# Last layer of a four-layer kernel: half 0's feed-forward moved behind half 1's front and softmaxes, banks by stage, groups of four, two and two tiles

**Trace summary.** The page is one execution under the profiler, slowest core; times in us unless marked ns, Lnnn a source line. Parts: engine busy times, 40 slices in busy tenths (PEclk is TensorE's granted clock), DMA queues, the critical chain, the costliest instruction groups (busy, mean ns, idle before and its releaser), DMA issues.

```text
span 259.1 us, 5219 instructions
## 1 busy us (share of the span) xinstructions
PE 194.4 (75%) x1746; PEld 164.6 (64%) x1746; DVE 112.4 (43%) x382; ACT 113.5 (44%) x319; POOL 116.8 (45%) x151
## 2 busy tenths in 40 slices
PE   1699799984999203999999895998746778345775
PEld 1568477654668102999989794997734767233664
DVE  1450655575561450263500329821299845036431
ACT  1356311320302120465556565299722754961533
POOL 4000222243117184079777898999645443311220
PEclk9999999996875755699999999799995799955699
DMA  6999999899002317999779948920120000000001
GB/s 182 210 376 403 404 374 324 295 323 343 8 0 67 136 43 218 390 378 355 266 229 251 377 168 260 342 77 30 41 84 3 0 14 10 10 10 3 1 13 30
DMA packets 29580, 45.64 MB, mean 176 GB/s; under 512 B 3306, under 2 KB 12266, under 8 KB 29298
## 3 DMA queue, kind: packets, MB, share of 16 engines
q1 hardware_dynamic: 26146, 41.30, 46.8%
q0 software_dynamic: 1472, 3.03, 3.2%
q10 hardware_dynamic: 1936, 0.99, 2.4%
HBM read 40.76 MB, written 4.54 MB: 175 GB/s over the span
## 4 chain that ended last, share of the span: by engine, by line
PE 48%; DVE 15%; ACT 13%; POOL 9%; issue 8%; DMA 6%; POOLq 0%; SPq 0%; DVEq 0%; ACTq 0%
PE bank L1242 44%; POOL y_rows L468 3%; ACT hid L651 3%; ACT kx L677 2%; DMA early<-in_early 2%; DVE sc L1118 2%; DMA y_rows<-eo,back_u 1%; PE bank L1311 1%; DVE smax L1122 1%; ACT vb L688 1%; ACT ffn_h L715 1%; POOL xg_rows L456 1%; DVE rows_tm L1090 1%; POOL sums L435 1%; DMA xg<-xg_rows 1%
## 5 line engine op out<-in xcount | busy, mean ns | idle before, releaser
L651 ACT ACTIVATE hid<-bank,b_col 128x128 f32<-128x128 f32 x120 | 34.2, 369 | 26.1 <-PE bank L1242 25.9
L468 POOL DMA_INDIRECT y_rows<-eo,back_u x30 | 29.7, 990 | 19.4 <-ACT eo L660 12.7
L1242 PE MATMUL bank<-l_w,hid 128*128 128x128 f32 x240 | 33.2, 282 | 6.3 <-DVE eo L1084 3.5
L1242 PE MATMUL bank<-xg_t,l_w 128*128 128x128 f32 x240 | 34.5, 292 | 1.4 <-ACT xg_t L640 1.4
L1242 PEld LDWEIGHTS bank<-l_w,hid 128*128 128x128 f32 x240 | 29.8, 195 | 7.7 <-ACT hid L651 3.8
L1242 PEld LDWEIGHTS bank<-xg_t,l_w 128*128 128x128 f32 x240 | 31.4, 205 | 2.3 <-ACT xg_t L640 2.0
L434 POOL TENSOR_SCALAR veps<-stat 128x1 f32<-128x1 f32 x16 | 3.5, 221 | 62.0 <-DVE stat L868 62.0
L1242 PE MATMUL bank<-early 128*128 128x128 f32 x154 | 26.8, 321 | 5.5 <-DMA early<-in_early 5.5
L1242 PEld LDWEIGHTS bank<-early 128*128 128x128 f32 x154 | 23.5, 229 | 11.6 <-issue 6.1
L604 ACT ACTIVATE gel<-bank 128x512 f32<-128x512 f32 x8 | 4.8, 595 | 37.9 <-PE bank L1242 37.9
L456 POOL DMA_INDIRECT xg_rows<-hfx,place_u x16 | 16.1, 1008 | 4.7 <-issue 4.7
(11 more groups left out here) (214 smaller groups left out, 407.8 us busy)
## 6 DMA issues: line engine op xcount, KB each, us to landing
l_w<-in_w SPq DMA_DIRECT2D x60, 256.0 KB, 3.9
l_w<-in_wi SPq DMA_DIRECT2D x32, 256.0 KB, 5.2
l_w<-in_wo SPq DMA_DIRECT2D x32, 256.0 KB, 5.9
bias<-in_fside SPq DMA_DIRECT2D x1, 2048.0 KB, 10.8
xg<-xg_rows SPq DMA_DIRECT2D x2, 709.5 KB, 6.7
late<-in_late SPq DMA_DIRECT2D x1, 1026.0 KB, 9.1
yk<-y_rows SPq DMA_DIRECT2D x8, 128.0 KB, 2.3
xg_rows<-xg ACTq DMA_DIRECT2D x1, 967.5 KB, 14.8
```

The costliest lines, as they stand in the source:

```text
L468: pool.indirect_dma_start(y_d[hv][:, :], bass.IndirectOffsetOnAxis(ap=back_u[:, hv, k:k + 1], axis=0), eo[:, g % EO, :], None).then_inc(d_ ...
L651: act.activation(hid[:, g % HID, w], bank[HID_BANK[g % 2]][:, w], ACT.Relu, bias=b1_col[:, hv, c, k:k + 1]).then_inc(relu_ready, 1)
L1242: return pe.matmul(out, lhsT, rhs, start=start, stop=stop)
```

**Timings so far.**

| what | before |
|---|---|
| median of 3 runs | 263.65 us (263.55 to 263.95) |
| the profiled execution, its own time | 260.92 us |
| its span | 259.1 us |
| TensorE busy | 194.4 us (75%) |
| VectorE busy | 112.4 us (43%) |
| ScalarE busy | 113.5 us (44%) |
| GpSimd busy | 116.8 us (45%) |
| mean granted clock of TensorE | 0.867 |

**Computes.**

```python
def _L3_cond_ref(src, src_mask, timestep, attention_bias, W_ada, b_ada, Wq, ...):
    ...
    x = _ln(src) * (1.0 + scale) + shift
    q, k, v = ...                                   # 16 heads of 8, within a sample of 32 tokens
    scores = jnp.einsum('bhqd,bhkd->bhqk', q / math.sqrt(HEAD_DIM), k)
    scores = scores + attention_bias
    scores = jnp.where(src_mask, -jnp.inf, scores.astype(jnp.float32))
    probs = jax.nn.softmax(scores, axis=-1)
    ctx = jnp.einsum('bhqk,bhkd->bhqd', probs, v)
    x = x + (ctx @ Wo + bo)
    h = _ln(x) * g2 + beta2
    ff = _gelu2(h @ W1 + b1) @ W2 + b2              # 128 -> 512 -> 128
    return x + ff
```

**Change tried.** The queues of the last layer are written in another order, and the banks are dealt out by stage instead of by tile. Scores use two banks in turn; each waits until the bias of the score before the last has been added (`score_read`). Projection, context turn and norm turn of all tiles use banks 6 and 7 in turn; the context turn of tile t waits for `h4_ready` of tile t - 2. The feed-forward runs in groups of tiles 0 to 3, 4 and 5, 6 and 7, in `FFN`; its up matmuls have 512 or 256 moving columns and its GELUs are as wide. `ffn_h` lies where the experts' buffers were. Bias addition and maxima are two functions. The core of the diff:

```diff
 VW = 36
+FFN = ((0, 4, 1), (4, 2, 2), (6, 2, 2))
 K2 = LO + E
...
         ctx_t = sb("ctx_t", [P, 2, P])
-        h_t = sb("h_t", [P, 2, P])
-        ffn_h = sb("ffn_h", [P, 2, C, P])
         sc = sb("sc", [P, 4, J * P])
...
         vb = [place("vb0", [P, BH, HG, VW]), vb1]
+        place = region(region_m, region_h)
+        h_t = place("h_t", [P, N])
+        ffn_wide, ffn_narrow = place("ffn_wide", [P, C, 4 * P]), place("ffn_narrow", [P, C, 2 * P])
+        ffn_h = (ffn_wide, ffn_narrow, ffn_wide)
...
         HID_BANK, XG_BANK, Y_BANK = (0, 1), 5, (4, 2)
-        W_BO_BANK, N3_BANK, QK_BANK, V_BANK = 3, (6, 2), (7, 7, 3, 3, 5, 5, 5, 5), (6, 2)
-        SCORE_BANK, CTX_BANK, F1_BANK = (7, 3, 1, 2, 6, 7, 3, 1), 0, (4, 4, 4, 4, 4, 5, 4, 5)
-        X4_BANK = (6, 7, 3, 1, 2, 6, 7, 3)
-        TURN_COLS, F2_COLS = slice(2 * P, 3 * P), slice(3 * P, 4 * P)
+        W_BO_BANK, N3_BANK, QK_BANK, V_BANK = 3, (6, 6, 6, 6, 2, 1, 2, 1), (7, 7, 3, 3, 2, 1, 2, 1), (6, 2)
+        SCORE_BANK, CTX_BANK, X4_BANK = (3, 5), 0, (6, 7)
+        F1_BANK, F2_BANK = (4, 1), (3, 5, 3)
+        TURN_COLS = slice(2 * P, 3 * P)
...
             returned(1)
-            for t in range(T):
-                sp.wait_ge(out_ready, t + 1)
-                sp.dma_start(out_d[:, t:t + 1, :], out_tm[:, t:t + 1, :]).then_inc(d_out, 16)
-            sp.wait_ge(d_out, 16 * T)
+            for i, (t, n, _) in enumerate(FFN):
+                sp.wait_ge(out_ready, i + 1)
+                sp.dma_start(out_d[:, t:t + n, :], out_tm[:, t:t + n, :]).then_inc(d_out, 16)
+            sp.wait_ge(d_out, 16 * len(FFN))
...
                     act.wait_ge(x4_done, t - 1)
-                act.activation(ctx_t[:, t % 2, :], bank[X4_BANK[t]][:, TURN_COLS], ACT.Identity,
+                act.activation(ctx_t[:, t % 2, :], bank[X4_BANK[t % 2]][:, TURN_COLS], ACT.Identity,
                                bias=qkv_bias[:, 2:3]).then_inc(ctx_t_ready, 1)
...
                 act.wait_ge(n4_done, t + 1)
-                if t >= 2:
-                    act.wait_ge(f1_done, t - 1)
-                act.activation(h_t[:, t % 2, :], bank[X4_BANK[t]][:, TURN_COLS], ACT.Identity,
+                act.activation(h_t[:, t * P:(t + 1) * P], bank[X4_BANK[t % 2]][:, TURN_COLS], ACT.Identity,
                                scale=col("g2"), bias=col("beta2")).then_inc(h4_ready, 1)
-            def ffn_gelu(t):
-                act.wait_ge(f1_done, t + 1)
-                if t >= 2:
-                    act.wait_ge(f2_done, t - 1)
-                for c in range(C):
-                    act.activation(ffn_h[:, t % 2, c, :], bank[F1_BANK[t]][:, c * P:(c + 1) * P], ACT.Gelu_apprx_sigmoid,
-                                   bias=col("ffn_b1", c)).then_inc(ffn_ready, 1)
+            def ffn_gelu(i, piece):
+                _, n, chunks = FFN[i]
+                act.wait_ge(f1_done, (0, 4, 6)[i] + piece + 1)
+                if i == 2:
+                    act.wait_ge(f2_done, 1)
+                for k in range(chunks):
+                    c = piece * chunks + k
+                    act.activation(ffn_h[i][:, c, 0:n * P], bank[F1_BANK[piece % 2]][:, k * n * P:(k + 1) * n * P],
+                                   ACT.Gelu_apprx_sigmoid, bias=col("ffn_b1", c)).then_inc(ffn_ready, 1)
...
                 dve.wait_ge(nt3_done, t + 1 if t >= 4 else 4)
-                link(dve.tensor_tensor(out, by_sample(bank[N3_BANK[t // 4]][:, at:at + P]), per_sample(affine[:, 2, b0:b1]),
+                link(dve.tensor_tensor(out, by_sample(bank[N3_BANK[t]][:, at:at + P]), per_sample(affine[:, 2, b0:b1]),
                                        ALU.mult))
...
-            def scores(t):
+            def add_bias(t):
...
                 dve.wait_ge(score_done, t + 1)
-                then(dve.tensor_tensor(sc[:, t % 4, :].rearrange("p (b g s) -> p b g s", b=J, g=HG),
-                                       bank[SCORE_BANK[t]][:, :].rearrange("p (b g s) -> p b g s", b=J, g=HG),
-                                       bias[:, t // 4, :, i:i + J, :].rearrange("p g b s -> p b g s"), ALU.add),
-                     score_read, t + 1)
+                dve.tensor_tensor(sc[:, t % 4, :].rearrange("p (b g s) -> p b g s", b=J, g=HG),
+                                  bank[SCORE_BANK[t % 2]][:, :].rearrange("p (b g s) -> p b g s", b=J, g=HG),
+                                  bias[:, t // 4, :, i:i + J, :].rearrange("p g b s -> p b g s"), ALU.add)\
+                    .then_inc(score_read, 1)
+            def maxima(t):
+                dve.wait_ge(score_read, t + 1)
                 dve.tensor_reduce(smax[:, t, :], by_sample(sc[:, t % 4, :]), AX.X, ALU.max).then_inc(smax_ready, 1)
...
                 dve.wait_ge(x4_done, t + 1)
-                link(dve.bn_stats(stat4[:, t % 4, 0:6], bank[X4_BANK[t]][:, 0:P]))
+                link(dve.bn_stats(stat4[:, t % 4, 0:6], bank[X4_BANK[t % 2]][:, 0:P]))
                 dve.bn_aggr(stat4[:, t % 4, 6:8], stat4[:, t % 4, 0:6]).then_inc(var4_ready, 1)
...
                 dve.wait_ge(rstd4_ready, t + 1)
-                dve.tensor_scalar(nrm_tm[:, t, :], bank[X4_BANK[t]][:, 0:P], stat4[:, t % 4, 6:7], rstd4[:, t % 4:t % 4 + 1],
+                dve.tensor_scalar(nrm_tm[:, t, :], bank[X4_BANK[t % 2]][:, 0:P], stat4[:, t % 4, 6:7], rstd4[:, t % 4:t % 4 + 1],
                                   ALU.subtract, ALU.mult).then_inc(n4_ready, 1)
...
                     dve.wait_ge(score_read, 4)
-                then(dve.tensor_tensor(out_tm[:, t, :], bank[X4_BANK[t]][:, 0:P], lt("b2"), ALU.add), x4_kept, t + 1)
-            def result(t):
-                x = out_tm[:, t, :]
-                dve.wait_ge(f2_done, t + 1)
-                dve.tensor_tensor(x, x, bank[X4_BANK[t]][:, F2_COLS], ALU.add).then_inc(out_ready, 1)
+                then(dve.tensor_tensor(out_tm[:, t, :], bank[X4_BANK[t % 2]][:, 0:P], lt("b2"), ALU.add), x4_kept, t + 1)
+            def result(i):
+                t, n, _ = FFN[i]
+                rows = out_tm[:, t:t + n, :]
+                dve.wait_ge(f2_done, i + 1)
+                dve.tensor_tensor(rows, rows, by_tile(bank[F2_BANK[i]][:, 0:n * P]), ALU.add).then_inc(out_ready, 1)
...
                 elif t == 4:
-                    pe.wait_ge(score_read, 4)
-                elif t > 4:
-                    pe.wait_ge(x3_ready, t)
+                    pe.wait_ge(eo1_ready, SLOT_BLOCKS)
+                elif t == 5:
+                    pe.wait_ge(relu_ready, C * NBLK)
+                elif t > 5:
+                    pe.wait_ge(k_ready, t - 1)
                 pe.wait_ge(n3_ready, t + 1)
                 at = t * P if t < 4 else 0
-                pe.transpose(bank[N3_BANK[t // 4]][:, at:at + P], nrm_tm[:, t, :], ident).then_inc(nt3_done, 1)
+                pe.transpose(bank[N3_BANK[t]][:, at:at + P], nrm_tm[:, t, :], ident).then_inc(nt3_done, 1)
...
                     pe.wait_ge(qkv_bias_ready, 1)
-                elif t == 4:
-                    pe.wait_ge(xg_t_ready, 2 * GROUPS)
-                elif t > 4:
-                    pe.wait_ge(k_ready, t)
-                at = t % 2 * 2 * P
+                at = t % 2 * 2 * P if t < 4 else 2 * P
                 o, rows = bank[QK_BANK[t]], x3_t[:, t * P:(t + 1) * P]
...
                 pe.wait_ge(x3_ready, 4 * hv + 4)
+                if hv:
+                    pe.wait_ge(k_ready, 7)
                 for i in range(4):
...
-                o = bank[SCORE_BANK[t]]
+                o = bank[SCORE_BANK[t % 2]]
                 pe.wait_ge(qx_ready, t + 1)
-                pe.wait_ge(k_ready, max(t + 1, 2 * t + 2 if t < 2 else 0))
-                if t == 2:
-                    pe.wait_ge(relu_ready, C * NBLK)
-                elif t == 3:
-                    pe.wait_ge(eo1_ready, SLOT_BLOCKS)
-                elif t >= 4:
-                    pe.wait_ge(out_ready, t - 3)
+                pe.wait_ge(k_ready, max(t + 1, 4))
+                if t == 1:
+                    pe.wait_ge(xg_t_ready, 2 * GROUPS)
+                elif t >= 2:
+                    pe.wait_ge(score_read, t - 1)
                 for j in range(J):
...
                     pe.wait_ge(ctx_div, t)
+                else:
+                    pe.wait_ge(relu_ready, C * NBLK)
                 for hg in range(HG):
...
                     pe.wait_ge(v_ready, H4 * J)
-                elif t < 4:
-                    pe.wait_ge(score_read, t)
-                elif t == 4:
-                    pe.wait_ge(v_ready, 2 * H4 * J)
+                elif t == 1:
+                    pe.wait_ge(k_ready, 2)
                 else:
-                    pe.wait_ge(score_read, t)
-                pe.transpose(bank[X4_BANK[t]][:, TURN_COLS], ctx_tm[:, t % 2, :], ident).then_inc(ctx_turned, 1)
+                    pe.wait_ge(h4_ready, t - 1)
+                pe.transpose(bank[X4_BANK[t % 2]][:, TURN_COLS], ctx_tm[:, t % 2, :], ident).then_inc(ctx_turned, 1)
...
                 pe.wait_ge(ctx_t_ready, t + 1)
-                o = bank[X4_BANK[t]][:, 0:P]
```

(233 more changed lines are left out.)

11 lines of the change are left out of this document (5 added, 6 removed).

**Forecast.** No engine is full from about 185 us on; queue order sets the time, half 1's scores waiting for half 0's feed-forward. Terms -7.65 -1.3 -1.5 -1 +1.5 +1.2 give about -8.7 us: 255.0 us, between 250.0 and 260.0.

**After the run.** Change in run time: -4.9%.

| what | before | after |
|---|---|---|
| median | 263.6 us (261.8 to 263.95, 4 runs) | 252.41 us (249.19 to 253.31, 4 runs) |
| ratio, 95% interval | | 0.9513 (0.9405 to 0.9621) |
| profiled execution, its own time and its span | 260.92 us, 259.1 us | 249.19 us, 247.4 us |
| first bias addition of the last layer | 186.83 us | 183.88 us |
| from there to the end of the span (below: the stretch) | 72.3 us | 63.5 us |

A forecast was written before the change was run, and what follows sets the result against it.

The forecast's parts named there:

- first term: Before the scores of tile 5: TensorE's idle wait of 7.65 us for half 0's results counted as gone, of the chain.
- One table load of 1.28 us off the path: Last layer: one of the two table loads of 1.28 us goes off the path, -1.3 us in the sum.
- 1.5 us gained and 1.5 us lost by the clock: TensorE work at full instead of half clock gains 1.5 us; thinner work in half 1's front loses 1.5 us.
- 1 us for wider GELUs, 16 instead of 32: Feed-forward on ScalarE: 32 GELUs of 368 ns become 16 wider ones, a gain of 1 us.
- 1.2 us lost because the last two tiles end as a pair: End of the kernel: finishing two tiles together lengthens the final up, GELU, down and add by about 1.2 us.
- Half 0's feed-forward as filler: Half 0's feed-forward becomes filler behind half 1's context; the sum has no separate term for it.
- The rival in which it stands in line: Behind the last context, feed-forwards don't fill waits: 8.5 us, bank exchanges 2 us more, about 265.5 us; chance of slower 0.09.
- the sum of -8.7 us: Whole change: -7.65 -1.3 -1.5 -1 +1.5 +1.2, about -8.7 us.

**Why the prediction was right in its time and wrong in its first term.**

**Main cause.** The kernel gained 11.2 us in the median. Between the two profiles 8.8 us of it lie in the rewritten stretch, from the first bias addition of the last layer to the end, and they are there because half 1's front and scores no longer wait for half 0. There were two such waits side by side. One was a bank gate: the scores of half 1 took a PSUM bank only after a result addition of half 0 had read it. The other was the order in the queues: queries and keys of half 1 stood behind a GELU of half 0 in ScalarE's queue. With both taken out of the old order (the scores no longer wait for the result additions, and half 0's feed-forward is left out) the stretch fell by 12.1 us, from 72.3 to 60.1 us, at a like granted clock (0.81 and 0.80). With the gate alone opened it fell by 2.3 us, to 70.0 us (clock 0.80), since each query copy still stood behind a GELU. With the feed-forward alone left out it fell by 2.7 us, to 69.6 us, since the scores still waited for result additions, up to 4.0 us at a time.

The last number is a lower bound. Its profile had a granted clock of 0.70, and TensorE was busy for 42.0 us in its stretch, against 36.2 us for the same 448 matmul records with the gate open too. If all of these 5.8 us lay on the path, the feed-forward alone would have brought 8.5 us at the higher clock; this is an estimate from the two busy times. By it the gate was worth 3.7 to 9.5 us with the feed-forward gone, and 2.3 us with it in place. So each wait hid a part of the other, but how large a part stays open, and so does whether the shut gate itself brings the lower clock.

The change takes away both waits and still has to do the feed-forward. It pays at least 2.5 us for it in the new place: with it left out, the changed kernel's stretch falls from 63.5 to 61.0 us, at a clock of 0.69 instead of 0.79. TensorE was busy there for 40.6 us, 4.4 us more than for the same work in the old order with both waits gone, so at a like clock the price lies between 2.5 and 6.9 us (an estimate as above). For the same reason the 61.0 us and the 60.1 us of the old order without gate and feed-forward do not say whether the rest of the new order and the new banks bring anything. No run has the new order with the old banks, or the reverse, so the change's parts are not priced one by one.

**The first term, a wait of TensorE of 7.65 us before the scores of tile 5, counted as gone from the path in full.** This step failed, twice. The wait stands before the scores of tile 7, not 5 (those of tile 4 start at 211.40 us, of tile 5 at 217.18 us, of tile 6 at 220.38 us). And almost all of it lay beside other work: with one result addition moved ahead in VectorE's queue it fell to 1.07 us, yet the next context came only 1.1 us earlier, because it then waited for ScalarE's value copies. The stretch was 72.9 us, no shorter than the 72.3 us before, as what follows the context ran at a lower clock. In the wait the delay of half 1's queries became visible, which were copied one every 5.5 us (205.18, 210.44, 215.81 and 221.60 us) instead of one every 3.1 us with both waits gone; it was not the cause of that delay. The prediction had named the gate, which alone was worth 2.3 us, and not the place of the queries behind the GELUs. That its 7.65 us came near what the two together brought less the price of the feed-forward is luck.

**One table load of 1.28 us off the path.** The two loads for the way to GELU and back to the exponent are gone, and the one left lies beside a matmul. Before, a load stood in ScalarE's queue right ahead of the first exponent of half 1, at 225.68 us, 0.03 us behind the copies and 0.01 us ahead of the exponent, and the chain that ended last runs through it. The size fits, but no run takes it alone: leaving half 0's feed-forward out of the old order removes two loads as well and brought 2.7 us in all. The Trainium skill's page "ScalarE: Activation LUTs" (section "What ACT_TABLE_LOAD costs") gives about 1283 ns for the load, with which the trace agrees, and a further 1380 ns of drain for each switch. The trace shows no such drain here: the copies before the load end at 225.65 us and the exponent starts at 226.97 us, 1.32 us later.

**1.5 us gained and 1.5 us lost by the clock.** The direction of both is right. Up to the first context of half 1 the granted clock was 0.73 after the change and 0.84 before; TensorE now stands idle for 5.0 us ahead of the first turn of half 1's front, and from there to 205 us the clock is 0.50. Behind the first context, where the feed-forward fills TensorE, it was 0.84 after and 0.75 before. Over the whole stretch the two are close, 0.79 and 0.81. No run separates the price of either.

**1 us for wider GELUs, 16 instead of 32.** Right in size; they are 12, not 16. With every up matmul and GELU cut back to 128 columns in the changed kernel, the stretch was 1.2 us longer, in single profiles at a like clock. It is ScalarE that gains (0.69 us for 1.14 us), not TensorE (1.02 us for 1.06 us).

**1.2 us lost because the last two tiles end as a pair.** Right. From the last output projection to the end of the span it was 9.35 us before (from 249.75 us) and 10.6 us after (from 236.81 us).

**Half 0's feed-forward as filler.** The sum had no price for it; it cost 2.5 us as read, and at most 6.9 us by the estimate above. The rival in which it stands in line, with 8.5 us for it and 2 us for bank exchanges and an end at 265.5 us, overstated it: a part of the work fills idle time of TensorE.

So the sum of -8.7 us met the 8.8 us of the stretch partly by luck: the largest term was priced from a wait that was nearly worthless alone, and the feed-forward was left out. And the predicted 255.0 us lies 2.6 us above the measured median, by about as much as the untouched part ahead of the last layer differs between the two profiles.

**What to carry to other kernels.**

A long wait in a trace is where a delay shows, not what it is worth: look at what the next step waits for before counting it. When two things hold the same work, take each away alone and then both; here the experiments read 2.3 us, 2.7 us and 12.1 us, and either single one would have said that its cause is small. Put the granted clock beside each length before comparing: one of these three profiles ran at 0.70 instead of 0.80, which hides up to 5.8 us. In queues that run in written order, put the work that others wait for first, and what nobody waits for behind it as filler, and give it buffers that the urgent work doesn't need.

**What the runs showed that was not expected.**

VectorE's second operation on the rows of tiles 5, 6 and 7, which reads two tensors in SBUF, took 1.15 us after the change, and 0.29 us for tile 4. From the timeline of after:

```profile
195.90 0.29 DVE L1120 TENSOR_TENSOR x_t<-x_t,affine 128x128 f32<-128x128 f32 x1
...
198.00 1.04 POOL L522 TENSOR_TENSOR qx<-q_s,late 128x512 f32<-128x512 f32 x1 [1.25 <-ACT q_s L679]
198.04 1.15 DVE L1120 TENSOR_TENSOR x_t<-x_t,affine 128x128 f32<-128x128 f32 x1
```

It is the same at 201.04 and 204.04 us, each time 0.04 us behind the start of GpSimd's operation, and it ends 0.15 us behind the end of it. That is 0.86 us for each of three tiles in a front that takes 3.0 us a tile. The maxima, which read one tensor in SBUF, aren't held: 0.69 us at 187.24 us, beside a GpSimd subtraction that starts at 186.69 us. This fits what the Trainium skill says in "SBUF — State Buffer" (section "Who interferes with whom"): a VectorE instruction with two SBUF inputs contends with a GpSimd instruction that reads SBUF.

The other surprise was the scatter of unchanged work: the first bias addition of the last layer lay between 183.88 and 191.69 us in eight profiles, whose kernels do the same work up to there, with a mean granted clock ahead of it of 0.92 and 0.87 at these two ends. Why one execution gets a lower clock there than another stayed open.
